# Each scan step of a state-space block as two interleaved chains of 256 columns

**Profiler page.** How to read it: one execution, slowest core, us unless ns; L and a number is a source line. 1 busy time by engine, 2 the same in 40 slices (tenths; PEclk the granted TensorE clock), 3 DMA queues, 4 the chain that set the end, 5 groups by cost and what they waited for, 6 DMA issues and landing times.

```text
span 1673.6 us, 35071 instructions
## 1 busy us (share of the span) xinstructions
PE 1480.6 (88%) x11792; PEld 905.8 (54%) x11792; DVE 1502.3 (90%) x2394; ACT 1092.4 (65%) x2756; POOL 928.7 (55%) x828
## 2 busy tenths in 40 slices
PE   5689999999999999999999999999999999999875
PEld 4555555555555565555555555556555555555331
DVE  2389999999999999999999999999999999999993
ACT  4767666677766667766667776666777666677510
POOL 2355565656565665556565655556655656656411
PEclk8889999999999999999999999999999999999787
DMA  5111101110101111110111011011101011111100
GB/s 188 27 28 28 39 23 39 40 35 25 38 24 35 38 39 29 31 39 20 38 39 39 23 37 31 28 38 39 32 27 39 20 38 39 39 26 29 31 16 19
DMA packets 64665, 60.03 MB, mean 36 GB/s; under 512 B 24576, under 2 KB 51552, under 8 KB 64496
## 3 DMA queue, kind: packets, MB, share of 16 engines
q1 hardware_dynamic: 64624, 59.50, 12.7%
HBM read 23.81 MB, written 8.39 MB: 19 GB/s over the span
## 4 chain that ended last, share of the span: by engine, by line
DVE 79%; issue 13%; PE 2%; ACT 2%; POOL 1%; DVEq 1%; SPq 1%; DMA 0%; POOLq 0%; ACTq 0%
DVE g L771 37%; DVE w L762 37%; DVE par L725 1%; ACT taps L554 1%; DVE rs L701 1%; PE a_ps L305 1%; DVE rs L707 1%; DVE prod L714 0%; DVE tmp L721 0%; DMA mask_s<-mask_d 0%; DVEq L761 0%; PE b_ps L362 0%; POOL y_sum L792 0%; POOL yg L798 0%; PE a_ps L409 0%
## 5 line engine op out<-in xcount | busy, mean ns | idle before, releaser
L762 DVE SCALAR_TENSOR_TENSOR w<-xb,par,g 128x512 f32<-128x512 f32 x1024 | 768.8, 751 | 71.6 <-PE xb L326 11.4
L771 DVE TENSOR_SCALAR g<-w,par 128x512 f32<-128x512 f32 x1024 | 670.5, 655 | 27.2
L305 PEld LDWEIGHTS a_ps<-x_t,w_in_s 128*128 128x128 f32 x4096 | 524.7, 193 | 153.2 <-issue 106.5
L305 PE MATMUL a_ps<-x_t,w_in_s 128*128 128x128 f32 x4096 | 558.8, 280 | 25.3 <-ACTq L628 15.8
L326 PE MATMUL xb<-xs,sel_s 96*128 96x512 bf16 x1024 | 395.6, 387 | 117.5 <-DVE w L762 114.7
L362 PE MATMUL b_ps<-w_out_s,yg 128*128 128x512 f32 x512 | 275.0, 621 | 14.4 <-ACT rstd L596 11.0
L340 PE MATMUL y_ps<-g,cw 128*32 128x512 f32 x2048 | 280.4, 620 | 4.8 <-DVE g L771 4.8
L554 ACT ACTIVATE taps<-a_ps,vec_s 128x128 f32<-128x128 f32 x1024 | 270.8, 415 | 7.8 <-PE a_ps L305 7.8
L326 PEld LDWEIGHTS xb<-xs,sel_s 96*128 96x128 bf16 x1024 | 100.0, 98 | 308.4 <-DVE w L762 279.8
L212 POOL TENSOR_TENSOR cv<-taps 128x512 f32<-128x512 f32 x62 | 69.1, 1115 | 268.4 <-ACT taps L554 268.4
L362 PEld LDWEIGHTS b_ps<-w_out_s,yg 128*128 128x128 f32 x512 | 91.4, 193 | 119.7 <-issue 94.0
(11 more groups left out here) (91 smaller groups left out, 1658.1 us busy)
## 6 DMA issues: line engine op xcount, KB each, us to landing
xs<-parts SPq DMA_DIRECT2D x192, 128.0 KB, 2.4
x_in<-x_d SPq DMA_DIRECT2D x32, 256.0 KB
x_res<-x_d SPq DMA_DIRECT2D x32, 256.0 KB
out_d<-o_sb SPq DMA_DIRECT2D x32, 256.0 KB
w_in_s<-w_in_d SPq DMA_DIRECT2D x4, 512.0 KB, 7.5
w_in_s<-w_in_d SPq DMA_DIRECT2D x1, 2048.0 KB, 11.2
w_out_s<-w_out_d SPq DMA_DIRECT2D x1, 2048.0 KB, 16.1
prm<-pr SPq DMA_DIRECT2D x128, 12.0 KB, 1.8
```

The source lines that it names most:

```text
L305: mm = pe.matmul(a_ps[job_bank(k, kp, place)][:, TOK * s:TOK * s + TOK], w_in_s[:, c, col0 + chan(jh):col0 + chan(jh) + P], x_t[:, chunk_p ...
L762: dve.scalar_tensor_tensor(out=w[:, :], in0=xb[t % XB][:, :], scalar=par[kp][:, 0, t:t + 1], in1=g[:, (t - 1) % RING, :], op0=ALU.mult, op ...
L771: dve.tensor_scalar(g[:, t % RING, :], w[:, :], par[kp][:, 1, t:t + 1], par[kp][:, 2, t:t + 1], ALU.min, ALU.max).then_inc(clipped, 1)
```

**Old kernel.**

| | before |
|---|---|
| time, median of 3 runs | 1676.91 us |
| span of the profiled execution | 1673.6 us |
| busy, share of the span | PE 88%, DVE 90%, ACT 65%, POOL 55% |
| chain that ended last, by engine | DVE 79%, issue 13%, PE 2%, ACT 2% |
| chain that ended last, by line | DVE g L771 37%, DVE w L762 37% |
| L762 multiply-add, 128x512, x1024 | 768.8 us busy, mean 751 ns, min/median/max 750/751/754 |
| L771 clip, 128x512, x1024 | 670.5 us busy, mean 655 ns, min/median/max 446/546/1623 |
| granted TensorE clock, 800 to 1200 us | 1.00 |

**Reference program.**

```python
xr, gate = jnp.split(x @ W_in.T, 2, axis=-1)
xr = xr + t_emb[:, None, :]
xc = silu(conv4(xr))                      # per channel, 4 taps
xn = layernorm(xc) * ln_g + ln_b
Bm, Cm, dt = jnp.split(xn @ W_xproj.T, 3, axis=-1)
dt = jnp.tanh(dt @ W_dt.T + b_dt) * 0.01
Ad = 1.0 + dt * A                         # A = -tanh(A_log)
Bd = Bm * jnp.minimum(norm(xn), 1.0)
def step(h, inputs):
    ad, bd, xt, ct = inputs
    h = jnp.clip(h * ad[:, :, None] + bd[:, :, None] * xt[:, None, :], -10.0, 10.0)
    yt = jnp.einsum('bd,bdh->bh', ct, h)
    return (h, yt)
_, ys = jax.lax.scan(step, h0, (Ad, Bd, xn, Cm))
y = ys.transpose(1, 0, 2) + D * xn
out = x + y * silu(gate) @ W_out.T
```

**Patch.** Each multiply-add and each clip becomes two instructions, of columns 0 to 255 and 256 to 511. The order in a step is multiply-add left, multiply-add right, (the small instructions, where there are any,) clip left, clip right. Each half waits only for the same half's predecessor. The semaphores `x_used` and `clipped` now count halves, so the waits of TensorE on them count double; TensorE still waits for both halves.

```diff
             def bring_x(k, kp, t):
                 q = t // (T // 4)
                 if not (at(k, 0) and t < XB):
-                    pe.wait_ge(x_used, k * T + (t - XB + 1))
+                    pe.wait_ge(x_used, k * (2 * T) + 2 * (t - XB + 1))
...
             def contract(k, slot):
                 grp, r = slot // 4, slot % 4
-                pe.wait_ge(clipped, k * T + 4 * slot + 4)
+                pe.wait_ge(clipped, k * (2 * T) + 2 * (4 * slot + 4))
...
-                    if not (first and t == 0):
-                        dve.wait_ge(clipped, k * T + t)
-                    dve.scalar_tensor_tensor(out=w[:, :], in0=xb[t % XB][:, :], scalar=par[kp][:, 0, t:t + 1],
-                                             in1=g[:, (t - 1) % RING, :], op0=ALU.mult, op1=ALU.add).then_inc(x_used, 1)
+                    for h in range(2):
+                        cols = slice(256 * h, 256 * h + 256)
+                        if not (first and t == 0):
+                            dve.wait_ge(clipped, k * (2 * T) + (2 * t - 1 + h))
+                        dve.scalar_tensor_tensor(out=w[:, cols], in0=xb[t % XB][:, cols], scalar=par[kp][:, 0, t:t + 1],
+                                                 in1=g[:, (t - 1) % RING, cols], op0=ALU.mult, op1=ALU.add).then_inc(x_used, 1)
...
-                    dve.wait_ge(x_used, k * T + (t + 1))
-                    dve.tensor_scalar(g[:, t % RING, :], w[:, :], par[kp][:, 1, t:t + 1], par[kp][:, 2, t:t + 1],
-                                      ALU.min, ALU.max).then_inc(clipped, 1)
+                    for h in range(2):
+                        cols = slice(256 * h, 256 * h + 256)
+                        dve.wait_ge(x_used, k * (2 * T) + (2 * t + 1 + h))
+                        dve.tensor_scalar(g[:, t % RING, cols], w[:, cols], par[kp][:, 1, t:t + 1], par[kp][:, 2, t:t + 1],
+                                          ALU.min, ALU.max).then_inc(clipped, 1)
```

**Outcome.** Slower: a run takes 21.8% more time than it did.

The kernel after takes 2042.16 us (median of 4 runs, 2040.48 to 2043.77) against 1676.57 us before (1675.12 to 1677.93): 1.218 times as long, 95% interval 1.217 to 1.220, or 366 us more. The forecast was slower, at 1722 us with a range of 1650 to 1790; the time is far outside it.

What follows compares the result with a forecast made beforehand. The prediction took VectorE to bound the scan. To the 1676.57 us before it added near nothing for the step, about 25 us for small instructions and 20 us for clip stalls: 1722 us, range 1650 to 1790.

Steps and rivals of the forecast that it cites:

- VectorE bounds the scan, TensorE stays behind: In the scan, VectorE sets the time at 1.37 us per undisturbed step; TensorE stays behind it, its work unchanged.
- The undisturbed step, 1.28 to 1.46 us from the cost of a half of each instruction: Scan step on VectorE: 1.28 to 1.46 us against 1.37, so minus 90 to plus 90 us over 1,024 steps.
- The small VectorE instructions between multiply-add and clip lose their gap, 25 us: Nine small instructions of each chunk: without a gap each costs 0.1 us more, times 288, about 25 us.
- Clips stall behind GpSimd more often, as a pass may start between the two clips of a step, 20 us: Clips on VectorE: two per step ask twice, and a GpSimd pass may start between them; 20 us more, wide margin.

**Why the prediction was wrong.**

The measured outcome is 366 us slower. Its main cause: clips stopped by GpSimd's passes, its elementwise instructions over 512 columns. A clip and a pass exclude each other, and the split gave the passes a second place to get in, between the left and the right clip. The time by which clips were longer than a free clip (mean minus median duration, times their number) rose from 112 us to 344 us, by 232 us. With GpSimd's passes cut to 16 or 32 columns the change cost 121 us instead of 366 (1548.62 us without the split, 1669.28 with it; one run each), and the mean clip was as short as the median one. The kernel without the split waited 30 us more for TensorE there, so up to 150 us of the cost may be independent of the passes. With the clips reading PSUM instead of SBUF no clip was held, and the kernel took 1991.98 us, 50 less, though its free step was 0.26 us longer.

Point by point:

- **VectorE bounds the scan, TensorE stays behind.** Right: VectorE 92% busy, TensorE down from 88% to 78%. VectorE waited 15.6 us for TensorE's broadcasts, 11.4 before, although TensorE's mean granted clock fell from 0.975 to 0.939.
- **The undisturbed step, 1.28 to 1.46 us from the cost of a half of each instruction.** Right, toward the upper end: 1.43 us against 1.37, 61 us in all, where the forecast took the middle and added nothing. The split fills the gap behind each instruction, about 0.12 us behind the multiply-add, and pays the fixed part of another instruction, about 0.14 us. Two multiply-add halves took 0.79 us, as the one did with its gap; two clip halves 0.64 against 0.58. The Trainium skill, page "VectorE: DVE Perf Modes", section "The TRN2 errata — SBUF-src ops pay a fixed extra latency per instruction", says that the cost is paid per instruction, so that many small tiles pay it each time; by that rule, the trace agrees.
- **The small VectorE instructions between multiply-add and clip lose their gap, 25 us.** Right in kind, and too large (0.1 us times 288 instructions is 29 us, not 25). With the passes cut short, a step with a small instruction was 0.04 us longer than one without before the change (1.411 against 1.371) and 0.10 after (1.532 against 1.430), 17 us over 279 such steps.
- **Clips stall behind GpSimd more often, as a pass may start between the two clips of a step, 20 us.** This is the step that failed. The mechanism was named, and its size was missed by more than a factor of eleven: 232 us. I took it for a rare event. It is the usual one: a pass that comes while the left clip runs is served before the right clip, which comes later. In the kernel after, the second pass of the convolution held the right clip 60 times out of 62, where before the change it held a clip once in 62. The right clips waited 239 us for passes in all, the left ones 103, and the clips of before 119 (counted clip by clip).
- **What the prediction had no term for: code.** 12 gaps of 5.3 us on VectorE, one at each jump back of its loop, 64 us. The loop's body is larger, and the queue that loads code moved 94 packets instead of 17, two of them inside each gap. With VectorE's program written out without a loop the gaps were gone (49 packets), and the kernel took 1946.53 us, 96 less: beside the gaps, 27 us of held clips went, as the gaps had shifted clips against passes.

The sum is 61 + 232 + 64 = 357 us, and 374 with the 17 us of the small instructions, against 366 measured. The terms are then 8 us too high. The steps without a small instruction or a held clip give 11 us back: in all they lasted 22 us more than as many free steps before the change, and 11 us more after it.

The Trainium skill, page "SBUF — State Buffer", section "SBUF: two separate sides", describes an exclusive lock on a pair of ports between VectorE and GpSimd: whoever starts first has it for the whole instruction, and the other blocks. By that rule, the traces agree: a held clip ends 0.15 us (a clip of 512 columns 0.28 us) after the pass does, whenever that is. The same page has VectorE take the lock in a 2-port mode or with two SBUF inputs. That agrees with the clips from PSUM, of which none was held, and with the small instructions beside them that read SBUF, one of which went from a mean of 0.44 to 1.04 us. On who wins, the profile's start times follow the rule in most cases, not in all: 20 of the 264 right clips were held by a pass whose row begins up to 0.07 us after theirs, and there the measurement decides.

A first version of this explanation fell. With the multiply-add alone split there is no place between clips, and I expected the held time of before; it doubled to 222 us, and the kernel took 1973.52 us. With the clip alone split it was 332 us and 2114.63 us. So the second clip is one way for the passes to get ahead. Another is the moment at which they come. The third pass of the convolution shows it. In the kernel before, 59 of 62 of these passes began 0.10 to 0.23 us after a clip, took 1.45 to 1.57 us instead of 1.27 (their time where clips read PSUM), so waited for it, and held later clips for only 3 us in all. With the multiply-add alone split, one that began 0.03 us after a clip was served first, and this pass held 52 clips for 51 us. Whether the kernel before owes its low 112 us to a step that happens to fit the passes was not tested by itself.

**What to carry to other kernels.**

Where a clip like this one (f32, from SBUF to SBUF) on VectorE runs beside GpSimd, count the places at which a GpSimd pass can get in front of such an instruction, not only the instruction's own time: each added one can cost most of a pass (here the longest clip took 1.43 us where a free one takes 0.40). Count the moments too: with the multiply-add alone split no place was added, and the held time still doubled. Compare mean and median of the instruction in the profile; the difference times the count is what is lost to this now, and it is no measure of what will be lost once the rhythm changes. By these numbers, interleaving two halves pays only where the gap after an instruction (here about 0.12 us) is larger than the fixed part of one more instruction (about 0.14, an estimate from the durations at 32 and 512 columns); and when a loop's body grows, look at the number of code packets and for "issue" gaps at the loop's turns.

**What the runs showed of the hardware that I had not expected.**

- A GpSimd pass is let in between two clips that stand back to back on VectorE, 264 times in this kernel, at 0.9 us each on average (239 us). In all these cases the pass begins before the recorded end of the left clip.
- A clip can lose even after it has begun by the profile's clock: one began at 802.04 us, the pass at 802.07, and the clip took 1.59 us.
- A clip half of 256 columns occupied VectorE 0.32 us from SBUF and 0.45 us from PSUM, where I had expected 0.39.
- VectorE's loop, which the kernel before ran without a gap, cost 5.3 us at each jump back once it had four instructions per step, and 5.2 us (62.3 / 12) or 4.2 us (50.0 / 12) with three.
